# Key and query stacks over 128 partitions instead of 99, and one key unit placed earlier in the order

### Which function is being tuned?

```python
# x [8, 64, 256], ctx [8, 1601, 256]; H = 16 heads of dh = 16
Kp = K @ Wk + bk;  Vp = Kp @ Wv + bv;  Qp = Q @ Wq + bq
scores = einsum('bhqd,bhkd->bhqk', Qh, Kh) / sqrt(dh)
attn = softmax(scores)
Oh = Qh + einsum('bhqk,bhkd->bhqd', attn, Vh)
# then layernorm, Wo and gelu, layernorm; a small masked self-attention;
# a feed-forward layer of 8 experts, one per token
```

### Which lines change?

The stack gets eight rows per head dimension instead of six: two lead rows, then the six parts. The stack therefore spans all 128 partitions. The maximum rows are on partitions 0, 1 and 32, and the other lead rows are zero. The zeros are written once, at the start. The maximum is turned into rows by two sets of transposes and two ACT copies for a head group, instead of one of each. The last key unit stands ahead of the last six score and value units rather than behind them.

```diff
-    QR = 6 * DH
-    KR = QR + 3
+    PARTS = 6
+    GAP = P // DH
+    ROW = 2
+    LOW = 32
...
-        kst = ab("kst", [KR, H, SK], BF16)
-        qst = ab("qst", [KR, H, T], BF16)
-        qb = ab("qb", [QR, H, SQ], BF16)
+        kst = ab("kst", [P, H, SK + SK % 2], BF16)
+        qst = ab("qst", [P, H, T], BF16)
+        qb = ab("qb", [P, H, SQ], BF16)
...
-                elif unit_ != ("k", NKP - 1):
+                else:
                     at = EARLY + 4 * (n - early)
                     order += scores[at:at + 4]
-                else:
-                    order += scores[EARLY + 4 * (n - early):]
                 order.append(unit_)
-            return order
+            return order + scores[EARLY + 4 * (len(keys_) - early):]
...
-                        sp.dma_start(kst[slot:QR:6, g * HG + a * 4:g * HG + a * 4 + 4, :],
+                        sp.dma_start(kst[ROW + slot:P:GAP, g * HG + a * 4:g * HG + a * 4 + 4, 0:SK],
...
-                sp.dma_start(qst[slot:QR:6, :, :],
+                sp.dma_start(qst[ROW + slot:P:GAP, :, :],
...
-            pool.memset(kst[QR:KR, 0, :], 1.0).then_inc(s_kones, 1)
-            pool.wait_ge(s_kones, 1)
+            pool.memset(kst[:, HG:H, :].rearrange("p h n -> p (h n)").bitcast(F32), 0.0).then_inc(s_kzero, 1)
+            pool.wait_ge(s_kzero, 2)
+            for r, n in ((0, ROW), (LOW, 1)):
+                pool.memset(kst[r:r + n, 0, :], 1.0).then_inc(s_kones, 1)
+            pool.wait_ge(s_kones, 2)
...
-                        act.activation(qst[QR:KR, n * HG:(n + 1) * HG, bass.ds(i * SQ, SQ)],
-                                       bank[0][:, 0:HG * SQ // 2].bitcast(BF16)[0:3, :]
-                                       .rearrange("p (h q) -> p h q", q=SQ), ACT.Copy).then_inc(s_mrow, 1)
+                        for r, m in ((0, ROW), (LOW, 1)):
+                            act.activation(qst[r:r + m, n * HG:(n + 1) * HG, bass.ds(i * SQ, SQ)],
+                                           bank[0][:, 0:HG * SQ // 2].bitcast(BF16)[r:r + m, :]
+                                           .rearrange("p (h q) -> p h q", q=SQ), ACT.Copy).then_inc(s_mrow, 1)
...
+            act.wait_ge(s_const, 3)
+            act.activation(qst[:, :, :].rearrange("p h t -> p (h t)").bitcast(F32).rearrange("p (a b) -> p a b", b=P),
+                           ident[:, :].unsqueeze(1).broadcast_to([P, H * T // 2 // P, P]), ACT.Copy, scale=0.0
+                           ).then_inc(s_qzero, 1)
             act.wait_ge(l_wk, 32)
...
-                                pe.wait_ge(s_mrow, 2 * i)
+                                pe.wait_ge(s_mrow, 4 * i)
...
-                                               kst[0:QR, h, key:key + w], start=True, stop=True)
+                                               kst[:, h, key:key + w], start=True, stop=True)
...
                         for j in range(NPJ):
-                            mm = pe.transpose(bank[0][:, 0:HG * SQ // 2].bitcast(BF16)[0:3, j * P:(j + 1) * P],
-                                              mpt[:, j, 0:3], identb[:, :])
+                            mm = pe.transpose(rows_[0:ROW, j * P:(j + 1) * P], mpt[:, j, 0:ROW], identb[:, :])
+                        for j in range(NPJ):
+                            mm = pe.transpose(rows_[LOW:LOW + 1, j * P:(j + 1) * P], mpt[:, j, ROW:ROW + 1],
+                                              identb[:, :])
...
-                                               kst[0:KR, h, t * P:t * P + keys(t)],
-                                               qst[0:KR, h, bass.ds(b * SQ, SQ)],
+                                               kst[:, h, t * P:t * P + keys(t)],
+                                               qst[:, h, bass.ds(b * SQ, SQ)],
...
+            dve.memset(kst[:, 0:HG, :].rearrange("p h n -> p (h n)").bitcast(F32), 0.0).then_inc(s_kzero, 1)
```

More of the change, by code:

```diff
@@ L49, in perceiver_kernel @@
     NKP = 2 * NC
-    QR = 6 * DH
-    KR = QR + 3
+    PARTS = 6
+    GAP = P // DH
+    ROW = 2
+    LOW = 32
+    assert ROW + PARTS == GAP and LOW % GAP == 0
     VW = DH + 1
@@ L231, in perceiver_kernel @@
         s_ones = sem("s_ones")
+        s_kzero = sem("s_kzero")
+        s_qzero = sem("s_qzero")
         s_kones = sem("s_kones")
@@ L1016, in _ @@
             sp.dma_start(bqc[:, :], bq.rearrange("(k p) -> p k", p=P), allow_slow_non_contiguous=True).then_inc(l_w, 16)
-            sp.wait_ge(s_kones, 1)
-            sp.dma_start(kst[QR:KR, 1:H, :], kst[QR:KR, 0:1, :].broadcast_to([KR - QR, H - 1, SK])
-                         ).then_inc(l_kones, 16)
             for n, vec in enumerate((bq, bv, bo, g0, b0, g1, b1)):
@@ L1053, in stack_keys @@
                     for slot, part in enumerate((0, 0, 0, 1, 1, 2)):
-                        sp.dma_start(kst[slot:QR:6, g * HG + a * 4:g * HG + a * 4 + 4, :],
+                        sp.dma_start(kst[ROW + slot:P:GAP, g * HG + a * 4:g * HG + a * 4 + 4, 0:SK],
                                      k_scr[part, g * P + a * 64:g * P + a * 64 + 64, :].rearrange("(h d) n -> d h n", d=DH)
                                      ).then_inc(l_kst[2 * g + a], 16)
+            sp.wait_ge(s_kzero, 2)
+            sp.wait_ge(s_kones, 2)
+            for r, n in ((0, ROW), (LOW, 1)):
+                sp.dma_start(kst[r:r + n, 1:H, 0:SK], kst[r:r + n, 0:1, 0:SK].broadcast_to([n, H - 1, SK])
+                             ).then_inc(l_kones, 16)
             sp.wait_ge(s_qparts, 1)
@@ L1063, in _ @@
             sp.wait_ge(l_qw, 48)
+            sp.wait_ge(s_qzero, 1)
             for slot, part in enumerate((0, 1, 2, 0, 1, 0)):
-                sp.dma_start(qst[slot:QR:6, :, :],
+                sp.dma_start(qst[ROW + slot:P:GAP, :, :],
                              q_scr[part].rearrange("(h d) t -> d h t", d=DH)).then_inc(l_qst, 16)
@@ L1095, in batch_queries @@
             def batch_queries(i):
-                pool.tensor_copy(qb[:, :, :], qst[0:QR, :, bass.ds(i * SQ, SQ)]).then_inc(s_qb, 1)
+                pool.tensor_copy(qb[:, :, :], qst[:, :, bass.ds(i * SQ, SQ)]).then_inc(s_qb, 1)
             def body(i, first):
@@ L1312, in body @@
                         if u == 0:
+                            if first:
+                                pe.wait_ge(l_kones, 32)
                             pe.wait_ge(l_kst[2 * g], i * 96 + 96)
@@ L1343, in body @@
                         else:
-                            pe.wait_ge(s_mrow, 2 * i + 1)
+                            pe.wait_ge(s_mrow, 4 * i + 2)
+                        rows_ = bank[0][:, 0:HG * SQ // 2].bitcast(BF16)
                         for j in range(NPJ):
-                            mm = pe.transpose(bank[0][:, 0:HG * SQ // 2].bitcast(BF16)[0:3, j * P:(j + 1) * P],
-                                              mpt[:, j, 0:3], identb[:, :])
+                            mm = pe.transpose(rows_[0:ROW, j * P:(j + 1) * P], mpt[:, j, 0:ROW], identb[:, :])
+                        for j in range(NPJ):
+                            mm = pe.transpose(rows_[LOW:LOW + 1, j * P:(j + 1) * P], mpt[:, j, ROW:ROW + 1],
+                                              identb[:, :])
                         mm.then_inc(s_mtr, 1)
@@ L1352, in body @@
                         if u == 0:
-                            pe.wait_ge(s_mrow, 2 * b + g + 1)
-                            if first:
-                                pe.wait_ge(l_kones, 16)
+                            pe.wait_ge(s_mrow, 4 * b + 2 * g + 2)
                         if not (first and n < 2):
@@ L1516, in body @@
                         dve.wait_ge(s_mstep, m0 + 4)
-                        dve.tensor_tensor(mpt[:, :, 2], nr[:, :], mpt[:, :, 1], ALU.subtract).then_inc(s_mp, 1)
+                        dve.tensor_tensor(mpt[:, :, ROW], nr[:, :], mpt[:, :, 1], ALU.subtract).then_inc(s_mp, 1)
                     elif kind == "o" and not first:
```

### What does the profiler show before the change?

One profiled execution on the slowest core, in us unless ns is written; L12 is line 12 of the kernel. 1 busy time (PEld: TensorE's weight loads), 2 busy tenths in 40 slices (PEclk: granted clock), 3 DMA queues, 4 the chain that ended last, 5 costly groups with the idle time before them and its releaser, 6 DMA issues.

```text
span 661.6 us, 15329 instructions
## 1 busy us (share of the span) xinstructions
PE 562.5 (85%) x5429; PEld 407.6 (62%) x5429; DVE 332.0 (50%) x736; ACT 297.6 (45%) x578; POOL 174.3 (26%) x241
## 2 busy tenths in 40 slices
PE   2977899889989998998999899899988455499997
PEld 2654577567757766776776677578567324256665
DVE  2645554656556465655636555553661655322221
ACT  2412565546556554655655465565535121022222
POOL 2223313512431350243135024313620100401111
PEclk9966999999999999998999999999989575589999
DMA  8688636835962682586278259607820810268882
GB/s 227 136 229 215 148 89 180 217 67 173 223 149 84 187 217 57 173 223 149 89 187 218 50 173 223 149 0 188 221 54 1 261 57 0 82 215 293 292 293 81
DMA packets 67446, 103.77 MB, mean 157 GB/s; under 512 B 7616, under 2 KB 46257, under 8 KB 67424
## 3 DMA queue, kind: packets, MB, share of 16 engines
q1 hardware_dynamic: 53312, 88.79, 50.4%
q10 hardware_dynamic: 13296, 13.12, 7.1%
q0 software_dynamic: 816, 1.58, 0.7%
HBM read 77.86 MB, written 25.59 MB: 156 GB/s over the span
## 4 chain that ended last, share of the span: by engine, by line
PE 35%; DMA 19%; issue 15%; SPq 13%; DVE 8%; POOL 8%; ACT 3%; POOLq 0%; DVEq 0%; ACTq 0%
SPq L1054 10%; PE bank L1378 8%; DMA kst<-k_parts 8%; DMA k_parts<-kp 7%; POOL kp L1109 7%; PE bank L726 5%; PE bank L745 4%; PE bank L1362 4%; PE bank L1291 3%; PE bank L1333 3%; PE bank L1273 2%; SPq L1045 2%; DMA x_sb<-in_x 1%; DVE cxT_part L1472 1%; DVE res L1483 1%
## 5 line engine op out<-in xcount | busy, mean ns | idle before, releaser
L1496 DVE TENSOR_REDUCE mx<-bank 128x1 f32<-128x512 f32 x192 | 121.7, 686 | 83.3 <-PE bank L1333 83.0
L1198 ACT ACTIVATE prob<-bank 128x512 f32<-128x512 f32 (+1 forms) x208 | 115.1, 594 | 92.3 <-PE bank L1362 91.0
L1378 PE MATMUL bank<-prob,vaug 128*34 128x128 f32 (+1 forms) x1664 | 111.0, 278 | 0.0
L1109 POOL TENSOR_TENSOR kp<-res,kp 128x512 bf16<-128x512 f32 x64 | 59.3, 927 | 173.9 <-DVE kp L1490 172.7
L1378 PEld LDWEIGHTS bank<-prob,vaug 128*34 128x34 f32 (+1 forms) x1664 | 88.8, 113 | 15.8 <-issue 9.4
L1291 PE MATMUL bank<-cxT_part,wk_part 128*128 128x512 f32 (+1 forms) x384 | 94.2, 384 | 2.9 <-DVE res L1483 2.9
L1207 ACT ACTIVATE res<-bank 128x512 f32<-128x512 f32 (+1 forms) x104 | 61.3, 597 | 64.0 <-PE bank L1307 45.4
L1125 POOL TENSOR_TENSOR vaug<-res 128x256 f32<-128x256 f32 (+1 forms) x104 | 74.3, 728 | 53.4 <-ACT res L1207 53.4
L1304 PE MATMUL bank<-wkv_parts,cxT_part 128*128 128x512 f32 (+1 forms) x208 | 83.5, 431 | 2.0 <-DVE qtok L1552 2.0
L1483 DVE SCALAR_TENSOR_TENSOR res<-bank,bkc,kp 128x512 f32<-128x512 f32 x64 | 40.5, 632 | 86.0 <-ACT kp L1183 85.9
L1333 PE MATMUL bank<-kst,qb 96*64 96x512 bf16 (+1 forms) x512 | 65.5, 355 | 20.0 <-DMA kst<-k_parts 19.6
(11 more groups left out here) (183 smaller groups left out, 530.5 us busy)
## 6 DMA issues: line engine op xcount, KB each, us to landing
kst<-k_parts SPq DMA_DIRECT2D x192, 200.1 KB, 5.3
w_sb<-in_L_ffn_W SPq DMA_DIRECT2D x18, 1024.0 KB, 5.9
cx<-in_ctx ACTq DMA_DIRECT2D x24, 512.0 KB, 4.1
k_parts<-kp SPq DMA_DIRECT2D x48, 256.0 KB, 4.3
k_parts<-kp SPq DMA_DIRECT2D x48, 144.2 KB, 4.8
qst<-q_parts SPq DMA_DIRECT2D x6, 256.0 KB, 5.1
a_slots<-empty SPq DMA_DIRECT2D x1, 1419.0 KB, 12.0
x_slots<-empty SPq DMA_DIRECT2D x1, 1408.0 KB, 6.1
```

Source lines behind the costliest of these rows:

```text
L1109: pool.tensor_tensor(kp[2][:, g, c * CH * P:c * CH * P + w], res[:, k % RR, 0:w], kp[1][:, g, c * CH * P:c * CH * P + w], ALU.subtract).th ...
L1198: act.activation(prob[0:rows_, n % RP, :], bkS[n % 2][0:rows_, :], ACT.Exp).then_inc(s_exp, 1)
L1378: mm = pe.matmul(bkO[r:r + 2 * VW, (jj // 2) * P:(jj // 2 + 1) * P], vaug[0:keys(t), t, 2 * jj:2 * jj + 2, :].rearrange("p h v -> p (h v)" ...
L1496: dve.tensor_reduce(mx[:, g * NPJ + j, c:c + 1], bkX(n)[:, :], AX.X, ALU.max).then_inc(s_mx, 1)
```

### What were the times without the change?

| | before |
|---|---|
| time, median of 3 (range) | 662.92 us (662.21 to 665.69) |
| profiled execution: span | 661.6 us |
| PE busy / weight loads | 562.5 us (85%) / 407.6 us |
| DVE / ACT / POOL busy | 332.0 / 297.6 / 174.3 us |
| PE idle ahead of L1333 (the "b" matmuls) until `kst` landed | 19.6 us in 16 waits, longest 2.7 us |
| L1362, score matmuls, 99 rows of contraction, 1664 of them | 74.1 us busy, weight loads 60.1 us |
| L1333, maximum matmuls, 96 rows, 512 of them | 65.5 us busy |
| `kst<-k_parts`, 192 transfers of 200.1 KB | median 5.3 us to landing |

### What did the forecast say?

PE was taken as nearly always busy, waiting 2.1 us a period for the second group's stack. Seven periods at -2.1 + 1.2 give -6 us, first batch perhaps -2, start +1 to 2: 657; predicted 657.5, range 647 to 667.

### Faster or slower?

New time over old: 1.038, so slower.

The changed kernel takes 689.41 us (median of four runs, 687.84 to 690.57) against 663.91 us before: a ratio of 1.038, 95% interval 1.0345 to 1.042. It is slower by 25.5 us; the range given ended at 667. The profiled execution spans 685.7 us, against 661.6 us.

The account below looks back on a forecast made before the run.

Parts of the forecast that it names:

- can give no more than 2.1 us: PE's wait for the second head group's key stack, 0.68 + 1.46 us a period: the most that can be gained.
- the way to the other side: Rows eight apart land more slowly than six, stack binds 1 us a period harder: about 670 us; slower by over 0.5%: 0.18.
- 0.97 busy from 226 to 240 us: DMA engines' load then; the earlier key write would mostly queue behind the first group's stack, leaving 1 to 2 us gain.
- The second copy: Extra ACT copy of maximum rows: 0.59 us, with four transposes 0.9 us a period at batch end; mid-batch pair about 0.3.
- The key unit moved forward: Last key unit 2.8 us earlier, so PE's wait for the second group's stack gives back 1 to 2 of 2.1 us.
- the full 2.1: The whole stack wait taken as gained: -2.1 + 1.2 = -0.9 us a period at best, -6 us over seven loop periods.
- The 661 us for DMA holding the stack back: Alternative total, about 661 us, where DMA holds back the second head group's stack.
- The start: Zeroing `qst` on ACT before the loop: some 4.7 us, of which 1 to 2 us charged.
- 128 rows of contraction: Matmuls contracting over 128 rows instead of 99 should cost the same.
- The possible gain of 8 us from full-height loads: Faster full-height weight loads, 5 ns on each of 1664 score matmuls, another 8 us: possible, not likely.

### Why was the prediction wrong?

The prediction was 657.5 us, range 647 to 667, slower by over 0.5% at 0.18; the kernel takes 689.4 us against 663.9.

**The main cause: where the key rows land.** Laying the six parts of a head dimension eight partitions apart instead of six makes the transfers that read the key stack back slower, and PE waits for that stack in every batch. With the new layout alone (one copy of the maximum rows, the last key unit in its old place) the kernel took 681.9 us. With the rows of that kernel put six partitions apart, and nothing else of its layout changed, it took 663.0 us: 19 us for where the rows lie. The packets of 3202 bytes, which only the key stack has, took a median of 231 ns before, 264 ns in the changed kernel, 266 ns with the layout alone and 238 ns with its rows six apart. In six batch periods of the profiled executions eight apart costs 12.9 us (360.79 against 347.90). About half of it is idle time of PE, 6.7 us; the other half, 6.2 us, is PE busy longer with the same work (324.66 against 318.47 us), with four short stretches at half clock in these periods where six apart has none.

The step that failed is the price of the new layout's transfers: the sum has no term for them. The prediction said that the wait "can give no more than 2.1 us, however fast the transfers of the new layout are", and bounded only the gain. Slower landing stood as the way to the other side, with 1 us a period and 670 us. The measured 19 us over seven periods is 2.7 us each. The prediction read the DMA engines as 0.97 busy from 226 to 240 us, and that was the warning: behind busy engines, packets that are 12% longer by the median and 8% by the mean (249 against 231 ns) land the stack's last transfer in 7.30 us eight apart and 6.71 six apart, and the key write queued behind in 6.79 us against 5.98.

**Why the spacing matters** is not settled by a run. Nor is it settled whether the spacing itself matters or the partitions above 97, since both changed together. The Trainium skill, in "SBUF — State Buffer", section "Door 1: The DMA port swizzle", says that bits 4 to 2 and bit 6 of the partition number choose one of 16 ports, and that bandwidth goes with the ports that a transfer reaches. Counted by that rule, sixteen rows eight apart reach 8 ports, and sixteen rows six apart reach 12 to 14, whichever part it is. By that rule eight apart would be slower although it spans more partitions, and the trace agrees in direction: in matching stretches it has 224 GB/s after, 244 before, and 243 with 128 partitions and rows six apart. No kernel here held the ports apart from the spacing itself.

**The clock, which the prediction did not mention.** The sum has no term for it. In the changed kernel TensorE's granted clock was 0.50 (1.2 GHz) in short stretches behind its waits for the stack and for the copies, where the same work had run at 1.00: ten in the batches of the changed kernel, three before. Six key matmuls took 2.91 us there and 1.65 us elsewhere. With matmuls that nothing uses put into the two waits the kernel fell from 689.4 to 683.7 us, with two such stretches left. So the clock is worth about 6 us of the 25.5 at the least. Of the 21.9 us by which six periods of the changed kernel are longer than before, 14.5 us are longer busy time of PE. In six periods, leaving the added matmuls out, PE was busy 10 to 12 us less than in the changed kernel, an estimate of what half clock cost there. Since filling the waits takes the stretches away, the clock is counted here as a consequence of the waits and is contained in the prices of the layout and of the copies, not added to them.

**The second copy** was priced at 0.9 us at the end and 0.3 us in the middle of each of seven periods, 8.4 us. Taking it out of the changed kernel gave 8.4 us, adding it alone to the kernel before cost 7.1 us: right in size, and partly by luck, since the parts differ. The wait at the end rose from 0.18 to 0.81 us as forecast. In mid-batch the sixteen score matmuls behind the copies took 1.19 us with the second copy added to the kernel before and 0.73 without it, which is more than the 0.3 us forecast. Three of the changed kernel's ten short stretches at half clock were left when the second copy was taken out, and the clock stood in no term. The four extra transposes cost nothing that shows (from the first of them to the next transpose of the context it is 0.33 us after and 0.32 us before).

**The key unit moved forward** was to give back 1 to 2 us a period, and the sum that gave 657 us took the full 2.1. The 661 us for DMA holding the stack back still needs about 1.5 us a period; with nothing given back the prediction's own terms add up to 672 us or more (662.9 + 8.4 + 1 to 2), above its range. With the old order put back the changed kernel took 690.3 us, so the new order gave 0.9 us in all or nothing. The prediction had a reason, that the earlier write queues behind the first group's stack, and then did not follow it. SyncE issues the write's first transfer right behind the stack's twelve, 7.8 us after the first of these in both kernels. Only the last one came 1.1 us sooner, and behind the slower stack transfers it landed in 7.50 us instead of 5.76, so the second group's stack started at 17.7 us after that point instead of 17.1. The new order took some waiting for the stack away (25.9 us with the old order, 18.5 with the new, and 1.4 and 4.4 us without a named cause), and put the transposes of the output into waits for ACT of 4.2 us in all, where they waited 1.3 us with the old order.

**The start** was charged 1 to 2 us. Zeroing on ACT takes 3.62 us (4.7 forecast) and the loop begins 0.2 us later than before: nearly all of it is hidden.

**128 rows of contraction** were to cost the same as 99, and did. Weight loads of the score matmuls are 102 ns after and 100 ns before, the maximum matmuls 355 ns in both; with rows six apart and 128 rows the kernel has the time of before. The Trainium skill, in "TensorE: Matmul & The Clock Gate", section "Step-by-step: what each phase is for", says that the time of a weight load goes with its columns and not with its rows; these rows agree. The possible gain of 8 us from full-height loads did not appear.

Together: layout 18 us (681.9 - 663.9), copies 8 us (689.4 - 681.0), order -1 to 0 us, which is the 25.5 measured.

### What carries over to other kernels?

Where the profile shows DMA engines fully busy ahead of a wait, price every change of the destination partitions of those transfers as a term of its own, in both directions, and time it alone: spanning more partitions is not the same as landing faster. An earlier unit of work brings a transfer forward only if its issue and its queue are free by then; here it gave back 0.9 us of a hoped 7 to 14, or nothing. Where the granted clock is seen to fall behind some waits, compare the engine's busy time as well as its idle time: a longer wait can cost twice, once as idle time and once as slower work behind it.

### What did the runs show of the hardware?

Sixteen rows of 3202 bytes for each of four heads, from the same DRAM rows in transfers of the same size, took a median of 266 ns a packet on partitions eight apart (2 to 127) and 238 ns six apart (2 to 97). The median of packets of every other size above 1 KB changed by no more than 1 ns.

A wait of 1.46 us for the stack before had work at 1.00 behind it, and one of 1.84 us after had 0.71 and 0.55; but a wait of 1.97 us in the kernel with the layout alone had 1.00 behind it again:

```profile
200.44 0.41 PE L1351 MATMUL bank<-kst,qb 128*64 128x512 bf16 x2 [1.97 <-DMA kst<-k_parts]
```

```profile
202.00:206.00 4.00, 4.00 (x78) 3.10 (x75) 2.58 (x4) 2.17 (x4) 0.00 (x0) 1.00 0.00 0
```

So the length of one wait does not decide it alone; what else does is open here. And matmuls whose result nothing reads, placed in such a wait, made a kernel 5.8 us faster.
